# Bidirectional Mamba with attention and experts: operands of GpSimd 8 bytes apart, a second product with C on GpSimd, the skip term by ScalarE and GpSimd, ScalarE's side work in two places

## The chip, the cores and the metric

The kernel runs on one core of a Trainium2 chip. The metric is the device time of one execution in microseconds. The engines are named as in the profile: PE (TensorE), DVE (VectorE), ACT (ScalarE), POOL (GpSimd), SP (SyncE, which issues the DMAs).

## The reference

The input `x` has 8 batches of 12 x 64 tokens of 256 features. Two layers follow; each runs four Mamba directions (row order and column order, each forward and backward), then a graph attention and a mixture of eight experts come once. One direction computes, for 512 channels and 16 states over 768 tokens:

```
def step(h, t):
    d_t, B_t, C_t, x_t = t
    dA = exp(d_t[..., None] * A)
    h = dA * h + (d_t * x_t)[..., None] * B_t[:, None, :]
    y = einsum('bds,bs->bd', h, C_t)
    return (h, y)
...
return swapaxes(ys, 0, 1) + xc * Dpar
```

`xc * Dpar` is the skip term. `xc` is the convolved and SiLU-ed input, `d` (delta) is a softplus; the result is multiplied by `silu(z)` and projected back to 256 features. A backward stage also closes with a layer norm.

## The kernel before

The Mamba part runs as 2 layers x 4 stages x 16 chunks, 128 rounds in all. A chunk is half a sequence (384 tokens) of one batch; the 512 channels lie as 4 blocks of 128 partitions, so most tiles are 128 x (4 x 384). Stages 1 and 3 of a layer are the backward ones. In a round every engine works on the current chunk (`cur`) and, beside it, prepares the next (`nxt`), convolves the one after (`nn`) and closes the previous one (`prv`). The order of each engine's instructions is written out by hand: for each of the 16 states `s` the engine functions look up in tables (`PE_STEP`, `ACT_OUT`, ...) which side work stands at that state.

A state takes this path. POOL multiplies `du` by `B`, which a DMA has spread over the partitions in `b_wide`, into one of three `dbx` buffers (L570). ACT makes the decay factors, four of them, each into one of two PSUM banks (L930), so it is at most two scans ahead. DVE scans `hs` from both, four scans for one state (L1048). DVE then multiplies the 1536 elements of `hs` by `C`, which PE has widened into `c_bank` (L602), into `hc` (L994); PE adds `hc` into the PSUM tile `y_bank` with an identity matmul (L612). The product of state s - 1 stands behind the first scan of state s. `hs` and `hc` have two buffers each, so a product has to be done before the scan of two states later, and an addition before the product of two states later.

For state 1 (`POOL_C`) it is POOL that multiplies by `C`, from a tile `c_wide` loaded by DMA (L509); DVE waits for it ahead of state 3. The skip term is begun on PE: `begin_y` (L623) multiplies `xc` by diagonal matrices (`skip_diag`, set once a stage by POOL, L485) into `y_bank`, before any state is added. At the end of the chunk DVE gates `y_bank` with `sz` (L1000), behind the second scan of state 1 of the next round.

Side work that the change touches: POOL's two additions to `tmp` (L526, called T1 below), `delta` (L531) and `du` (L536) at states 8, 10, 11, 12, the subtractions of `low` (L517) and the normalisation (L544, L550, L554); PE's `low` matmul (L681) and the step matmuls (L690) that ACT reads with Abs and Relu (L849, L850); ACT's seeds of the convolution (L817), its reads of the output projection (L894), square (L899), the affine pair (L908). ACT does nearly all of it in one place, behind the first decay factor of a state.

Of the kernel before, what the change touches and what calls it, by code (L numbers as in the profile page):

```python
# [29 lines left out]
SLOTS = 4  # L30
PARTS = (64, 0, 32)
# [4 lines left out]
PE_SKIP, PE_LOW = 1, 2  # L36
# [3 lines left out]
PE_C_FIRST = range(2, 10)  # L40
PE_X = {1: (0,), 7: (1,), 8: (2,), 9: (3,)}
# [13 lines left out]
ACT_HALO = 14  # L55

POOL_C = 1
# [3 lines left out]
POOL_TAPS, POOL_SKIP, POOL_ROWS = 3, 7, 11  # L61
# [100 lines left out]
def mamba(nc, X, ident, eps5, w):  # L162
    with ExitStack() as ctx:
        def sb(name, shape, dt=F32):
            return ctx.enter_context(nc.sbuf_tensor(name, shape, dt))

        def sem(name, per, ahead=4):
# [21 lines left out]
        skip_diag = sb("skip_diag", [P, MC, P])  # L189
# [3 lines left out]
        xc = sb("xc", [P, 2, MC, HALF])  # L193
# [3 lines left out]
        tmp = sb("tmp", [P, MC, HALF])  # L197
# [11 lines left out]
        fwd_in = sb("fwd_in", [P, KC, HALF])  # L209
        res_in = sb("res_in", [P, KC, HALF])  # L210
# [25 lines left out]
        Y, SKIPPED = DS + 1, 1  # L236
# [7 lines left out]
        skip_set = sem("skip_set", 1)  # L244
# [29 lines left out]
        c_loaded = sem("c_loaded", 16)  # L274
        c_ready = sem("c_ready", DS - 1)
        cmul_done = sem("cmul_done", DS - 1)
        pool_cmul_done = sem("pool_cmul_done", 1)
        y_added = sem("y_added", Y)
# [70 lines left out]

        def vector_products(s):  # L350
            return s - 1 if s > POOL_C else s

# [10 lines left out]
        def _(sp):  # L363
# [39 lines left out]
            def load_c(ch):  # L403
                wait_apart(sp, pool_cmul_done, ch.g, 0, passed)
                sp.dma_start(c_wide[:, :], b_dram[ch.half, DS + POOL_C].partition_broadcast(P)
                             ).then_inc(c_loaded.sem, 16)
# [30 lines left out]
            def round_(cur, nxt, nn, prv):  # L437
                if prv is not None:
                    bring(prv)
                for s in range(DS):  # L440
                    if cur.first and s == (SP_OUT if prv is not None else 0):
                        load_w_out(cur)
                    if s == 0:
                        load_c(cur)
                    if s + SLOTS < DS:
                        load_b(cur, s + SLOTS)
                    if prv is not None and s == SP_FWD:
                        keep_fwd(prv)
                    if s == SP_B:
                        store_b(nxt)  # L450
                    if s + SLOTS >= DS:
                        load_b(nxt, s + SLOTS - DS)
                if prv is not None:
                    keep_res(prv)
                if cur.first:
                    wait_apart(sp, close_free, cur.g, 0, passed)
                    wait_apart(sp, weights_loaded, cur.stage, 16 * NW, passed)
                    load_weights(cur.l, cur.st + 1) if cur.st < STAGES - 1 else load_weights(NL - 1, 0)
# [11 lines left out]
        def _(pool):  # L470
# [23 lines left out]
            def set_skip(ch):  # L494
                pool.wait_ge(weights_loaded.sem, weights_loaded.at(ch.stage, 16 * NW))
                pool.wait_ge(y_added.sem, y_added.at(ch.g - 1, SKIPPED))
                diagonal(skip_diag[:, :, :], skip[:, ch.back], MC).then_inc(skip_set.sem, 1)
# [7 lines left out]
            def times_c(ch):  # L505
                pool.wait_ge(c_loaded.sem, c_loaded.at(ch.g, 16))
                pool.wait_ge(scan_done.sem, scan_done.at(ch.g, MC * (POOL_C + 1)))
                pool.wait_ge(y_added.sem, y_added.at(ch.g, 0))
                nc.gpsimd.tensor_tensor(hc[:, POOL_C % 2], hs[:, POOL_C % 2, :, 1:], wide(c_wide[:, :]), ALU.mult  # L509
                                        ).then_inc(pool_cmul_done.sem, 1)  # L510
# [46 lines left out]
            def start(c0, c1):  # L557
                set_taps(c0)
                set_skip(c0)
                for s in range(DS):  # L560
                    prepare(s, c0)

            def round_(cur, nxt, nn, prv):
                g = cur.g
                pool.wait_ge(du_ready.sem, du_ready.at(g, 1))
                for s in range(DS):
# [5 lines left out]
                    if s == POOL_C + 2:  # L572
                        times_c(cur)
# [7 lines left out]
                    if nxt.first and s == POOL_SKIP:  # L581
                        set_skip(nxt)
# [8 lines left out]
        def _(pe):  # L591
# [4 lines left out]
            def widen_c(ch, s):  # L596
                if s == 0:
                    pe.wait_ge(split_step.sem, split_step.at(ch.g, 5))
                if s == POOL_C:
                    return  # L600
# [4 lines left out]
            def add_state(ch, s):  # L605
                if s == POOL_C:
                    pe.wait_ge(pool_cmul_done.sem, pool_cmul_done.at(ch.g, 1))
                else:
                    pe.wait_ge(cmul_done.sem, cmul_done.at(ch.g, vector_products(s + 1)))
                flat = hc[:, s % 2].rearrange("p m n -> p (m n)")  # L610
                for c in range(0, MC * HALF, 512):
                    last = nc.tensor.matmul(y_bank[:, c:c + 512], ident[:, :], flat[:, c:c + 512],  # L612
                                            start=False, stop=(s == DS - 1), skip_group_check=True)
                last.then_inc(y_added.sem, 1)

            def begin_y(ch):
                pe.wait_ge(skip_set.sem, skip_set.at(ch.stage, 1))
                pe.wait_ge(xc_ready.sem, xc_ready.at(ch.g, 1))
                pe.wait_ge(yg_ready.sem, yg_ready.at(ch.g, 0))
                for m in range(MC):  # L620
                    cuts = [m * HALF] + [c for c in range(0, MC * HALF, 512) if m * HALF < c < (m + 1) * HALF] + [(m + 1) * HALF]
                    for c0, c1 in zip(cuts, cuts[1:]):
                        last = nc.tensor.matmul(y_bank[:, c0:c1], skip_diag[:, m, :],  # L623
                                                xc[:, ch.half, m, c0 - m * HALF:c1 - m * HALF],
                                                start=(c0 % 512 == 0), stop=False, skip_group_check=True)
# [100 lines left out]
            def beside(s, cur, nxt, nn, prv):  # L726
                if prv is not None and s in PE_OUT:
                    close(s, prv)
                if nxt is not None:
                    prepare(s, nxt, prv)  # L730
                convolve(s, nn, nxt, prv)
# [11 lines left out]
            def round_(cur, nxt, nn, prv):  # L743
                for s in range(DS):
                    if s in PE_C_FIRST:
                        widen_c(cur, s)
                    beside(s, cur, nxt, nn, prv)
                    if s == PE_SKIP:
                        begin_y(cur)
                    if s not in PE_C_FIRST:  # L750
                        widen_c(cur, s)
                    if s > 0:
                        add_state(cur, s - 1)
                    elif prv is not None:
                        add_state(prv, DS - 1)
# [9 lines left out]
        def _(act):  # L765
# [14 lines left out]
            def take_x(s, ch):  # L780
# [16 lines left out]
                if s in ACT_CONV:  # L797
                    m = ACT_CONV[s]
                    if m == 0:
                        act.wait_ge(y_added.sem, y_added.at(g - 2, SKIPPED))  # L800
# [25 lines left out]

            def keep_low(ch):
# [8 lines left out]
            def prepare(s, ch):  # L836
# [6 lines left out]
                for m in ACT_STEP.get(s, ()):  # L843
                    if m == 0:
                        act.wait_ge(delta_ready.sem, delta_ready.at(g, 0))
                        act.wait_ge(weights_loaded.sem, weights_loaded.at(ch.stage, 16 * NW))
                        act.wait_ge(a_ready.sem, a_ready.at(g - 1, 0))
                    act.wait_ge(step_made.sem, step_made.at(g, m + 1))
                    nc.scalar.activation(delta[:, half, m, :], STEP[m], ACT.Abs, bias=step_bias[:, back, m:m + 1])  # L849
                    nc.scalar.activation(tmp[:, m, :], STEP[m], ACT.Relu, bias=step_bias[:, back, m:m + 1]  # L850
                                         ).then_inc(step_read.sem, 1)
# [7 lines left out]
                if s == ACT_LN:  # L859
                    act.wait_ge(w_ready.sem, w_ready.at(g, 1))  # L860
                    act.wait_ge(relu_step.sem, relu_step.at(g, 1))
                    nc.scalar.activation(du[:, half], delta[:, half], ACT.Ln).then_inc(ln_ready.sem, 1)
                if s == ACT_V:
                    act.wait_ge(ln_ready.sem, ln_ready.at(g, 1))
                    nc.scalar.activation(delta[:, half], delta[:, half], ACT.Identity, bias=1.0, scale=-1.0
                                         ).then_inc(v_ready.sem, 1)

# [17 lines left out]
            def close(s, ch):  # L885
                if not ch.back and s in ACT_OUT:
# [7 lines left out]
                    nc.scalar.copy(fo[:, k, :], OUT[k]).then_inc(close_free.sem, 1 if k < KC - 1 else 1 + CLOSE - KC)  # L894
                if not ch.back:
                    return
                if s == ACT_SQUARE:
                    act.wait_ge(close_free.sem, close_free.at(ch.g, KC))
                    nc.scalar.activation(sq[:, :, :], fo[:, :, :], ACT.Square).then_inc(sq_ready.sem, 1)  # L899
# [11 lines left out]
            def start(c0, c1):  # L911
# [4 lines left out]
                for s in range(DS):  # L916
# [6 lines left out]
                    prepare(s, c0)  # L923
                    if s == DS - 1:
# [8 lines left out]
            def round_(cur, nxt, nn, prv):  # L933
# [3 lines left out]
                for s in range(DS):  # L937
                    for c in range(MC):
# [4 lines left out]
                        if c == (3 if s == ACT_SILU else 0):  # L943
# [22 lines left out]
                        if c == 1 and s == ACT_LOW:  # L966
                            keep_low(nxt)
# [10 lines left out]
            def end(ch, after):  # L978
                for m in (2, 3):
                    read_z(after, m)  # L980
                for s in range(DS):
                    close(s, ch)

# [3 lines left out]
        def _(dve):  # L987
            def times_c(ch, s):
                if s == POOL_C:
# [3 lines left out]
                dve.wait_ge(y_added.sem, y_added.at(ch.g, s - 1 if s < 2 else s))  # L993
# [3 lines left out]
            def gate_y(ch):  # L997
                dve.wait_ge(y_added.sem, y_added.at(ch.g, Y))
# [30 lines left out]
            def round_(cur, nxt, nn, prv):  # L1029
                g = cur.g  # L1030
                for s in range(DS):
# [6 lines left out]
                    if s == POOL_C + 2:  # L1038
                        dve.wait_ge(pool_cmul_done.sem, pool_cmul_done.at(g, 1))
                    dve.wait_ge(cmul_done.sem, cmul_done.at(g, vector_products(s - 1)))  # L1040
                    for c in range(MC):
# [9 lines left out]
                        if c == (1 if s == DVE_GATE else 0):  # L1051
# [637 lines left out]
```

## Time and profile before

| what | us |
| --- | --- |
| median of 3 runs | 12257.89 (12256.46 to 12258.31) |
| the profiled execution | 12257.91 |
| its span | 12256.1 |
| PE busy | 11274.9 (92%) |
| DVE busy | 11099.0 (91%) |
| POOL busy | 9688.1 (79%) |
| ACT busy | 8460.2 (69%) |

The first scan starts at 134.7 us and the last at 10825.4: the Mamba part is 87% of the span. In the profile a group's "busy" counts overlapping time once and its mean is the duration of one instruction, so instructions that follow each other start a little closer together than their duration says. "Idle before, <-releaser" is the time that the engine stood idle ahead of an instruction and what ended it. The profile's own line numbers are used throughout.

### The profile page before, as it was taken

The page shows a single profiled execution, that of the slowest core. Times are in us where ns is not written, and L with a number is a line of the kernel's source. Part 1 is how long each engine was busy: PE and PEld are TensorE (multiplying, and loading weights), DVE is VectorE, ACT ScalarE, POOL GpSimd, SP SyncE. Part 2 cuts the span into 40 slices and gives each one's busy share as a digit, 9 for nine tenths or more (in the row PEclk, how much of TensorE's full clock was granted, in tenths as well). Part 3 has the DMA queues.
Part 4 walks back from the last instruction along what each step waited for, and adds up shares of the span by engine and source line. Part 5 has one row for each costly group of instructions (what it writes and reads, how often), then busy time and mean ns, then how long its engine had stood idle before and what let it go on. Part 6 is the DMA issues. An engine that isn't in the chain of part 4 may idle for free. (4 is left out here: it accounts for less than half of the span.)

```text
span 12256.1 us, 147114 instructions
## 1 busy us (share of the span) xinstructions
PE 11274.9 (92%) x31734; PEld 5645.2 (46%) x31734; DVE 11099.0 (91%) x11556; ACT 8460.2 (69%) x16133; POOL 9688.1 (79%) x3157
## 2 busy tenths in 40 slices
PE   7999999999999999989999999999999999976899
PEld 3444444444444444444444444444444444444577
DVE  6999999999999999999999999999999999955333
ACT  6777777777777777777777777777777777731232
POOL 5888989998988999988888899998888999930000
PEclk9999999999999999999999999999999999987999
DMA  2111111111111111111111111111111111110000
GB/s 60 47 46 47 47 55 52 48 52 54 46 48 45 54 53 51 49 51 50 46 46 47 53 52 52 49 56 48 46 47 47 55 53 52 48 33 0 4 8 10
DMA packets 427594, 553.53 MB, mean 45 GB/s; under 512 B 87456, under 2 KB 407888, under 8 KB 426720
## 3 DMA queue, kind: packets, MB, share of 16 engines
q1 hardware_dynamic: 426720, 544.23, 15.0%
q8 instruction: 261, 4.28, 0.1%
q14 instruction: 613, 5.02, 0.1%
HBM read 493.68 MB, written 50.38 MB: 44 GB/s over the span
## 5 line engine op out<-in xcount | busy, mean ns | idle before, releaser
L570 POOL TENSOR_TENSOR dbx<-du,b_wide 128x1536 f32<-128x1536 f32 x2048 | 7038.4, 3449 | 727.7 <-DVE hs L1048 720.3
L1048 DVE TENSOR_TENSOR_SCAN hs<-a_bank,dbx 128x384 f32<-128x384 f32 (+1 forms) x7936 | 6967.5, 936 | 249.1 <-ACT a_bank L930 218.1
L930 ACT ACTIVATE a_bank<-delta,decay 128x384 f32<-128x384 f32 x7936 | 4497.8, 582 | 2262.7 <-DVE hs L1048 2223.9
L612 PE MATMUL y_bank<-hc,ident 128*128 128x512 f32 x12288 | 5650.3, 596 | 0.0
L612 PEld LDWEIGHTS y_bank<-hc,ident 128*128 128x128 f32 x12288 | 2286.2, 190 | 2517.0 <-issue 2278.0
L994 DVE TENSOR_TENSOR hc<-hs,c_bank 128x1536 f32<-128x1536 f32 x1920 | 3315.5, 1727 | 1.1 <-PE c_bank L602 0.8
L632 PE MATMUL prep_bank<-X,w_in 128*128 128x384 f32 x4144 | 1499.7, 495 | 209.9 <-DVE hs L1048 190.0
L668 PE MATMUL prep_bank<-xin,tap_diag 128*128 128x384 f32 x3120 | 1114.0, 493 | 60.5 <-ACT prep_bank L817 53.4
L632 PEld LDWEIGHTS prep_bank<-X,w_in 128*128 128x128 f32 x4144 | 749.1, 190 | 808.9 <-DVE hs L1048 274.6
L602 PE MATMUL c_bank<-bc_parts,pick 112*128 112x384 bf16 x1920 | 634.3, 330 | 396.2 <-DVE hc L994 392.5
L526 POOL TENSOR_TENSOR tmp<-tmp,du 128x1536 f32<-128x1536 f32 x258 | 889.6, 3448 | 8.6 <-ACT du L855 6.9
L668 PEld LDWEIGHTS prep_bank<-xin,tap_diag 128*128 128x128 f32 x3120 | 575.5, 189 | 651.6 <-ACT prep_bank L817 234.3
L602 PEld LDWEIGHTS c_bank<-bc_parts,pick 112*128 112x128 bf16 x1920 | 185.8, 97 | 1145.1 <-DVE hc L994 965.9
L713 PE MATMUL prep_bank<-sz,w_out 128*128 128x384 f32 x2048 | 702.5, 486 | 3.8 <-issue 3.8
L509 POOL TENSOR_TENSOR hc<-hs,c_wide 128x1536 f32<-128x1536 f32 x128 | 405.8, 3171 | 312.3 <-DVE hs L1048 312.3
L1418 POOL TENSOR_TENSOR held<-X,n 128x768 f32<-128x768 f32 x16 | 29.3, 1831 | 713.2 <-DVE n L1569 713.2
L1644 DVE SCALAR_TENSOR_TENSOR acc<-y_out,weight,acc 128x256 f32<-128x256 f32 x384 | 162.2, 478 | 467.5 <-PE y_out L1485 467.5
L713 PEld LDWEIGHTS prep_bank<-sz,w_out 128*128 128x128 f32 x2048 | 374.8, 189 | 233.4 <-issue 28.2
L1412 POOL MEMSET moe_mean_w<- 128x128 f32 x1 | 0.2, 204 | 587.2 <-POOLq L1079 587.2
L690 PE MATMUL prep_bank<-low,w_step 16*128 16x384 f32 x1032 | 402.0, 508 | 56.7 <-ACT xin L790 55.2
L536 POOL TENSOR_TENSOR du<-delta,xc 128x1536 f32<-128x1536 f32 x129 | 445.3, 3452 | 0.1
L531 POOL TENSOR_TENSOR delta<-delta,tmp 128x1536 f32<-128x1536 f32 x129 | 445.3, 3452 | 0.1
(166 smaller groups left out, 9731.7 us busy)
## 6 DMA issues: line engine op xcount, KB each, us to landing
b_wide<-bc_scratch SPq DMA_DIRECT2D x2052, 192.0 KB, 3.0
c_wide<-bc_scratch SPq DMA_DIRECT2D x128, 192.0 KB, 3.6
fwd_scratch<-fo SPq DMA_DIRECT2D x64, 384.0 KB, 2.5
fwd_in<-fwd_scratch SPq DMA_DIRECT2D x64, 384.0 KB, 3.4
res_scratch<-fo SPq DMA_DIRECT2D x32, 384.0 KB, 2.9
res_in<-res_scratch SPq DMA_DIRECT2D x32, 384.0 KB, 3.9
w_in<-in_L_conv_in_proj SPq DMA_DIRECT2D x9, 1024.0 KB, 5.6
bc_scratch<-low SPq DMA_DIRECT2D x129, 48.0 KB, 2.6
```

What stands on the lines that cost most here:

```text
L526: nc.gpsimd.tensor_tensor(tmp[:, :, :], tmp[:, :, :], du[:, half], ALU.add).then_inc(relu_step.sem, 1)
L531: nc.gpsimd.tensor_tensor(delta[:, half], delta[:, half], tmp[:, :, :], ALU.add).then_inc(delta_ready.sem, 1)
L536: nc.gpsimd.tensor_tensor(du[:, half], delta[:, half], xc[:, half], ALU.mult).then_inc(du_ready.sem, 1)
L570: nc.gpsimd.tensor_tensor(dbx_buffer(cur, s)[:, :, 1:], du[:, cur.half], wide(b_wide[:, s % SLOTS, :]), ALU.mult).then_inc(dbx_ready.sem, 1)
L602: nc.tensor.matmul(c_bank[:, 0:HALF], pick[:, s:s + 1].broadcast_to([NLOW, P]), bc_parts[:, ch.half, :], start=True, stop=True).then_inc(c ...
L612: last = nc.tensor.matmul(y_bank[:, c:c + 512], ident[:, :], flat[:, c:c + 512], start=False, stop=(s == DS - 1), skip_group_check=True)
L632: last = nc.tensor.matmul(to, w_in[:, ch.back, k, m * P:(m + 1) * P], rhs, start=(k == 0), stop=(k == KC - 1))
L668: last = nc.tensor.matmul(CONV[m], tap_diag[:, tap - 1, m, :], xin[:, m, tap:tap + HALF], start=False, stop=(tap == DCONV - 1), skip_group ...
L713: last = nc.tensor.matmul(OUT[k], w_out[:, m, k * P:(k + 1) * P], turned(ch, sz[:, ch.half, m, :]), start=(m == 0), stop=(m == MC - 1))
L930: return nc.scalar.activation(decay_bank(n)[:, 1:1 + HALF], delta[:, ch.half, c, :], ACT.Exp, scale=decay[:, ch.back, c, s:s + 1])
L994: nc.vector.tensor_tensor(hc[:, s % 2], hs[:, s % 2, :, 1:], wide(c_bank[:, 0:HALF]), ALU.mult).then_inc(cmul_done.sem, 1)
L1048: nc.vector.tensor_tensor_scan(hs[:, s % 2, c, first:], decay_bank(n)[:, first:1 + HALF], dbx_buffer(cur, s)[:, c, first:], 0.0, ALU.mult, ...
```

## The change

Tiles that POOL reads get another place: `xc`, `tmp`, `b_wide`, `fwd_in` and `res_in` start 8 bytes further, `c_wide` 12 bytes, and a row of `hs` is 388 elements long and not 385. State 11 is multiplied by C on POOL as well as state 1, with its own load into `c_wide`. The skip matmuls and `skip_diag` go; ACT makes `xc * skip` into `tmp` in states 14 and 15 (for the next chunk), and POOL adds it to state 1's product, which PE waits for. PE's addition of states 0 and 1 stands one state later, its `low` matmul one earlier. DVE's gate stands behind the third scan of state 1. ACT's side work is cut in two: output reads, square, seeds, the second step read of a state, `v` and the skip products stand behind the second decay factor.

```
+APART = 2
+HS_PITCH = 388
-PE_SKIP, PE_LOW = 1, 2
+PE_LOW = 1
+PE_X_FIRST = (1,)
+ACT_SKIP = {14: (0, 1), 15: (2, 3)}
-POOL_C = 1
+POOL_C = (1, 11)
+        def sb_apart(name, *dims):
+            size = 1
+            for d in dims:
+                size *= d
+            flat = sb(name, [P, APART + size])[:, APART:]
...
-        xc = sb("xc", [P, 2, MC, HALF])
+        xc = sb_apart("xc", 2, MC, HALF)
-        tmp = sb("tmp", [P, MC, HALF])
+        tmp = sb_apart("tmp", MC, HALF)
-        b_wide = sb("b_wide", [P, SLOTS, HALF])
-        c_wide = sb("c_wide", [P, HALF])
+        b_wide = sb_apart("b_wide", SLOTS, HALF)
+        c_wide = sb("c_wide", [P, 3 + HALF])[:, 3:]
-        hs = sb("hs", [P, 2, MC, 1 + HALF])
+        hs = sb("hs", [P, 2, MC, HS_PITCH])[:, :, :, 0:1 + HALF]
-        fwd_in = sb("fwd_in", [P, KC, HALF])
-        res_in = sb("res_in", [P, KC, HALF])
+        fwd_in = sb_apart("fwd_in", KC, HALF)
+        res_in = sb_apart("res_in", KC, HALF)
...
@@ SP
+                    for n, k in enumerate(POOL_C):
+                        if s == (k - 3 if n else 0):
+                            load_c(cur, k)
...
@@ POOL
+            def add_skip(ch):
+                k = POOL_C[0]
+                pool.wait_ge(skip_made.sem, skip_made.at(ch.g, MC))
+                pool.wait_ge(pool_cmul_done.sem, pool_cmul_done.at(ch.g, 1))
+                nc.gpsimd.tensor_tensor(hc[:, k % 2], hc[:, k % 2], tmp[:, :, :], ALU.add).then_inc(skip_added.sem, 1)
...
-                    if s == POOL_C + 2:
-                        times_c(cur)
+                    if s - 2 in POOL_C:
+                        times_c(cur, s - 2)
+                    if s - 2 == POOL_C[0]:
+                        add_skip(cur)
...
@@ PE
             def add_state(ch, s):
+                if s == POOL_C[0]:
+                    pe.wait_ge(skip_added.sem, skip_added.at(ch.g, 1))
+                elif s in POOL_C:
+                    pe.wait_ge(pool_cmul_done.sem, pool_cmul_done.at(ch.g, pool_products(s + 1)))
...
-            def begin_y(ch):
...
+                    if s == POOL_C[0] + 2:
+                        add_state(cur, s - 2)
                     beside(s, cur, nxt, nn, prv)
-                    if s == PE_SKIP:
-                        begin_y(cur)
...
+                    if s == POOL_C[0] + 1:
+                        add_state(cur, s - 2)
+                    elif s > POOL_C[0] + 1:
                         add_state(cur, s - 1)
...
@@ ACT
+            def prepare_later(s, ch):
+                g, half, back = ch.g, ch.half, ch.back
+                for m in ACT_STEP.get(s, ())[1:]:
+                    read_step(ch, m)
...
+                for m in ACT_SKIP.get(s, ()):
...
+                    nc.scalar.mul(tmp[:, m, :], xc[:, half, m, :], skip[:, back, m:m + 1]).then_inc(skip_made.sem, 1)
...
                             if prv is not None:
-                                close(s, prv)
-                            seed(s, nn, prv)
+                                normalise(s, prv)
                             prepare(s, nxt)
...
+                        if c == 1:
+                            if s == ACT_LOW:
+                                keep_low(nxt)
+                            if prv is not None:
+                                close(s, prv)
+                            seed(s, nn, prv)
+                            prepare_later(s, nxt)
...
@@ DVE
-                    if s == POOL_C + 2:
-                        dve.wait_ge(pool_cmul_done.sem, pool_cmul_done.at(g, 1))
+                    if s - 2 in POOL_C:
+                        dve.wait_ge(pool_cmul_done.sem, pool_cmul_done.at(g, pool_products(s - 1)))
...
-                        if c == (1 if s == DVE_GATE else 0):
+                        if c == (2 if s == DVE_GATE else 0):
```

## Rows read from the trace of the kernel before

**Rows 1.** Busy us of PE, PEld, DVE, ACT, POOL in one Mamba stretch; then clock.
```profile
1300.00:2300.00 1000.00, 935.15 (x2560) 449.72 (x2561) 985.17 (x975) 757.41 (x1458) 910.25 (x299) 1.00 0.17 52
```

**Rows 2.** Waits, whole run: us in total, times, longest us.
```profile
DVE hs L1048 <- ACT a_bank L930: 218.1, 382, 82.3
...
DVE hs L1048 <- POOL dbx L570: 24.9, 9, 13.9
```

**Rows 3.** DVE's timeline, backward round: start, us, line, count, [idle before].
```profile
2058.60 5.35 DVE L1048 TENSOR_TENSOR_SCAN hs<-a_bank,dbx 128x385 f32<-128x385 f32 x6
2063.87 1.73 DVE L994 TENSOR_TENSOR hc<-hs,c_bank 128x1536 f32<-128x1536 f32 x1
2065.51 3.54 DVE L1048 TENSOR_TENSOR_SCAN hs<-a_bank,dbx 128x385 f32<-128x385 f32 x4
...
2071.14 3.51 DVE L1048 TENSOR_TENSOR_SCAN hs<-a_bank,dbx 128x385 f32<-128x385 f32 x4 [0.44 <-ACT a_bank L930]
...
2092.65 3.51 DVE L1048 TENSOR_TENSOR_SCAN hs<-a_bank,dbx 128x385 f32<-128x385 f32 x4 [0.24 <-ACT a_bank L930]
...
2103.29 3.51 DVE L1048 TENSOR_TENSOR_SCAN hs<-a_bank,dbx 128x385 f32<-128x385 f32 x4 [0.39 <-ACT a_bank L930]
...
2108.36 3.50 DVE L1048 TENSOR_TENSOR_SCAN hs<-a_bank,dbx 128x385 f32<-128x385 f32 x4
2111.78 1.73 DVE L994 TENSOR_TENSOR hc<-hs,c_bank 128x1536 f32<-128x1536 f32 x1
...
2154.74 3.50 DVE L1048 TENSOR_TENSOR_SCAN hs<-a_bank,dbx 128x384 f32<-128x384 f32 x4 [0.44 <-ACT a_bank L930]
```

**Rows 4.** DVE's timeline, the waits at states 4, 6 and 7 of a forward round.
```profile
739.10 3.51 DVE L1048 TENSOR_TENSOR_SCAN hs<-a_bank,dbx 128x385 f32<-128x385 f32 x4 [0.44 <-ACT a_bank L930]
...
749.64 3.51 DVE L1048 TENSOR_TENSOR_SCAN hs<-a_bank,dbx 128x385 f32<-128x385 f32 x4 [0.32 <-ACT a_bank L930]
...
755.02 3.51 DVE L1048 TENSOR_TENSOR_SCAN hs<-a_bank,dbx 128x385 f32<-128x385 f32 x4 [0.22 <-ACT a_bank L930]
```

**Rows 5.** POOL's timeline, the same backward round.
```profile
2059.69 3.18 POOL L509 TENSOR_TENSOR hc<-hs,c_wide 128x1536 f32<-128x1536 f32 x1 [3.37 <-DVE hs L1048]
2062.82 10.24 POOL L570 TENSOR_TENSOR dbx<-du,b_wide 128x1536 f32<-128x1536 f32 x3
...
2110.01 3.48 POOL L570 TENSOR_TENSOR dbx<-du,b_wide 128x1536 f32<-128x1536 f32 x1
```

**Rows 6.** POOL's groups by shape: count, busy us, mean ns, idle before.
```profile
L570 POOL TENSOR_TENSOR dbx<-du,b_wide 128x1536 f32<-128x1536 f32 x2048 | 7038.4, 3449 | 727.7 <-DVE hs L1048 720.3 <-DMA b_wide<-bc_scratch 6.2 <-issue 1.2
...
L509 POOL TENSOR_TENSOR hc<-hs,c_wide 128x1536 f32<-128x1536 f32 x128 | 405.8, 3171 | 312.3 <-DVE hs L1048 312.3
L517 POOL TENSOR_TENSOR low<-low,bc_parts 64x384 f32<-64x384 f32 x258 | 235.6, 913 | 26.7 <-ACT bc_parts L834 26.7
L544 POOL TENSOR_TENSOR fo<-fo,fwd_in 128x768 f32<-128x768 f32 x64 | 116.3, 1818 | 46.7 <-ACT fwd_in L904 46.7
...
L485 POOL TENSOR_TENSOR tap_diag<-ident,taps 128x512 f32<-128x512 f32 x27 | 27.6, 1051 | 7.1 <-DMA w_low<-in_L_conv_x_proj 7.1
L501 POOL TENSOR_TENSOR w_out<-w_out,row_mean 128x1024 f32<-128x1024 f32 x8 | 15.1, 1892 | 0.9
```

**Rows 7.** PE's timeline, the same backward round.
```profile
2056.30 2.84 PE L623 MATMUL y_bank<-xc,skip_diag 128*128 128x384 f32 x12 [0.18 <-ACT xc L774]
...
2064.30 2.74 PE L612 MATMUL y_bank<-hc,ident 128*128 128x512 f32 x6
...
2067.63 1.55 PE L690 MATMUL prep_bank<-low,w_step 16*128 16x384 f32 x4 [0.43 <-ACT xin L790]
...
2112.56 2.10 PE L668 MATMUL prep_bank<-xin,tap_diag 128*128 128x384 f32 x6
```

**Rows 8.** ACT's group of the convolution seeds.
```profile
L817 ACT ACTIVATE prep_bank<-xin,conv_bias,taps 128x384 f32<-128x384 f32 x520 | 349.6, 672 | 8.3 <-ACT fwd_in L904 1.6
```

**Rows 9.** ACT's timeline, the first step read of that round.
```profile
2068.64 0.58 ACT L849 ACTIVATE delta<-prep_bank,step_bias 128x384 f32<-128x384 f32 x1 [0.57 <-PE prep_bank L690]
```

More of the change, by code:

```diff
@@ L558, in start @@
                 set_taps(c0)
-                set_skip(c0)
                 for s in range(DS):
@@ L612, in add_state @@
                     last = nc.tensor.matmul(y_bank[:, c:c + 512], ident[:, :], flat[:, c:c + 512],
-                                            start=False, stop=(s == DS - 1), skip_group_check=True)
-                last.then_inc(y_added.sem, 1)
-            def begin_y(ch):
[L617 to L625, printed above, removed]
+                                            start=(s == 0), stop=(s == DS - 1))
                 last.then_inc(y_added.sem, 1)
@@ L825, in read_z, with read_step @@
                 nc.scalar.copy(by_time(to) if ch.blk == 1 else to, projected(ch, ZP[m])).then_inc(z_read.sem, 1)
+            def read_step(ch, m):
+                g, half, back = ch.g, ch.half, ch.back
+                if m == 0:
+                    act.wait_ge(skip_added.sem, skip_added.at(g - 1, 1))
+                    act.wait_ge(delta_ready.sem, delta_ready.at(g, 0))
+                    act.wait_ge(weights_loaded.sem, weights_loaded.at(ch.stage, 16 * NW))
+                    act.wait_ge(a_ready.sem, a_ready.at(g - 1, 0))
+                act.wait_ge(step_made.sem, step_made.at(g, m + 1))
+                nc.scalar.activation(delta[:, half, m, :], STEP[m], ACT.Abs, bias=step_bias[:, back, m:m + 1])
+                nc.scalar.activation(tmp[:, m, :], STEP[m], ACT.Relu, bias=step_bias[:, back, m:m + 1]
+                                     ).then_inc(step_read.sem, 1)
             def keep_low(ch):
@@ L842, in prepare @@
                         nc.scalar.copy(bc_parts[rows, half, :], low[rows, :]).then_inc(split_step.sem, 1)
[L843 to L851, printed above, removed]
+                for m in ACT_STEP.get(s, ())[:1]:
+                    read_step(ch, m)
                 if s == ACT_U:
@@ L862, in prepare @@
                     nc.scalar.activation(du[:, half], delta[:, half], ACT.Ln).then_inc(ln_ready.sem, 1)
+            def prepare_later(s, ch):
+                g, half, back = ch.g, ch.half, ch.back
+                for m in ACT_STEP.get(s, ())[1:]:
+                    read_step(ch, m)
                 if s == ACT_V:
@@ L894, in close, with normalise @@
                     nc.scalar.copy(fo[:, k, :], OUT[k]).then_inc(close_free.sem, 1 if k < KC - 1 else 1 + CLOSE - KC)
+                if ch.back and s == ACT_SQUARE:
+                    act.wait_ge(close_free.sem, close_free.at(ch.g, KC))
+                    nc.scalar.activation(sq[:, :, :], fo[:, :, :], ACT.Square).then_inc(sq_ready.sem, 1)
+            def normalise(s, ch):
                 if not ch.back:
                     return
[L897 to L899 removed]
                 if s == ACT_RSTD:
```

80 lines of the change are left out of this document (41 added, 39 removed).

## The prediction

> **What bounds the kernel now.** I began with the page's busy shares, in which VectorE (DVE) and TensorE (PE) stand above 90%, and then took a stretch inside the Mamba part alone: there DVE is busy 985 of 1000 us, PE 935, POOL 910 and ScalarE (ACT) 757 [rows 1]. So DVE sets the pace there. The waits view confirms it: in the whole run DVE's scans waited 218.1 us for ACT's decay factors, 82.3 us of that in one piece at the start, and 24.9 us for POOL [rows 2]. The rest, 135.8 us over 128 rounds, is 1.06 us a round. A round is 83.60 us in a backward stage (2071.14 to 2154.74, the same instruction one round later) [rows 3].
>
> The reader has to see two things in DVE's timeline. A state is one scan, one product with C, three scans; a product costs 2065.51 - 2063.87 = 1.64 us from start to start, a scan (2111.78 - 2108.36) / 4 = 0.855 [rows 3]. And the waits sit at fixed places: 0.44 us at state 4, 0.24 at state 8 and 0.39 at state 10 of a backward round, 1.07 together [rows 3]; forward rounds show 0.44 at state 4 too, and 0.32 and 0.22 at states 6 and 7, 0.98 together [rows 4].
>
> **Part 1: state 11's product leaves DVE.** 128 products at 1.64 us: -210 us if nothing takes their place. On DVE the state-12 stretch shrinks from 5.07 to 3.42 us. PE is spared one widening matmul.
>
> **Part 2: POOL's duration per operation.** POOL gets two more 1536-element operations a round (product 11, skip add). It now issues 21 such, 3.41 us apart (10.24 us for three) [rows 5], two of 0.9 us and in backward rounds two of 1.8 us [rows 6]: about 73.4 us, 77 in backward rounds. With 23 at 3.41 it would need 80.2 and 83.8 us, against the 81 to 82 us that DVE would want. So everything hangs on what the 8 bytes do. The trace has no pair of inputs 8 bytes apart everywhere, so I bound it. Above: no gain, 3449 ns. Below: when the second input stands still (tap_diag 1051 ns for 512, w_out 1892 ns for 1024) an element costs (1892 - 1051)/512 = 1.64 ns, against (3449 - 1818)/768 = 2.12 for two moving inputs [rows 6]; at 1.64 a 1536-element operation takes 1892 + 512 x 1.64 = 2733 ns. That the relative position counts is seen in two rows: the C product takes 3171 ns, and it is the one whose hs rows have a pitch of 385 elements, so that its four rows stand at four different offsets (0, 4, 8, 12 bytes) to c_wide, where the other inputs keep one offset; and the bf16 input of `low` gives 1.9 ns an element, midway [rows 6]. The four rows save 278 ns. If all three non-zero offsets save alike, 8 bytes saves 93 ns a row: 3079. If 4 and 12 save half of what 8 does, 8 saves 139 a row: 3449 - 556 = 2893. I take 2893 ns, 2.85 from start to start, in the middle of both ends and derived from the nearest row. The ends kept are 2.70 and 3.41.
>
> The Trainium skill speaks against this part: "GPSIMD Engine Reference", section 3.1, puts a two-input operation at about 2.6 cycles an element and calls it a floor of the shared read port. By that rule the offset buys nothing, which is rival A below; the 1.97 cycles that 1.64 ns make at that page's 1.2 GHz, and the 3171 ns row, do not fit a floor of that height. The same skill's "SBUF — State Buffer", specifications table, has lines of 16 bytes, by which 8 bytes would put the two inputs half a line apart; no row here shows it directly.
>
> With 2.85 POOL needs 23 x 2.85 + 1.8 = 67.4 us (about 70.5 backward), far below DVE. What remains are places in the order:
> - State 4. POOL does product 1, the skip add and dbx(4) in one run, starting 0.23 us after state 1's scans end (2059.46, from 2058.60 + 0.86; POOL starts at 2059.69) [rows 3, 5]. DVE wants dbx(4) at 2068.1 (65.51 + 3 x 0.86), 8.64 us after. 0.23 + 3 x 2.85 + 0.1 = 8.9: 0.2 to 0.3 us late. The limit is 2.77 us an operation.
> - State 13. DVE must not scan it before product 11 is done. State 11's scans end at 2110.93 (2108.36 + 3 x 0.855) [rows 3], state 13 would start 3.42 later; product 11 takes 0.23 + 2.85 = 3.1: in time, if POOL is free by then. Now dbx(13) starts at 2110.01 [rows 5]; it stands at the end of an unbroken run (from dbx(10) on: T1, delta and du among six operations, each 0.56 shorter then), held only by state 10's scans at 2105.9, so dbx(13) is done near 2109.5 and POOL stands ready.
>
> **Part 3: the skip term.** PE's twelve skip matmuls go (2.84 us, 2.67 to the next start) [rows 7]: PE has spare time, nothing on DVE. ACT gets four scaled copies of 384 elements in states 14 and 15. Their nearest row is the seed, 672 ns, some 0.6 from start to start [rows 8]: 2.5 us a round on an engine with over 15 us to spare. ACT's room inside a state: the first factor may start when the scan before last ends, 0.855 before DVE's first scan of the state; the second is wanted 0.855 + 1.64 = 2.50 after it; the two take 1.1 of these 3.35 us, so about 2.1 to 2.2 are free for side work, and in the same way about 2.4 in total before the third. State 14 then holds 0.9 + 1.2 us, state 15 the same: hidden.
>
> PE must now wait for the skip add before it adds state 1, and adds it ahead of the step matmuls. Queued behind that wait: step matmuls, hence ACT's Abs and Relu, hence the decay factors of state 4. Now: state 1 added at 2064.30, step matmuls at 2067.63, ACT reads at 2068.64 after waiting 0.57, DVE waits 0.44 [rows 3, 7, 9]. After: the C matmul of state 3 comes first and needs product 2, done at 2065.5, so the add runs about 2065.9 to 2068.5 (skip add done at 2065.4, not the later one), steps start at 2068.5, ACT reads from 2069.5. Since only one pair is read ahead of the second decay factor it is ready at about 2071.05, as now (0.44 us); the second pair makes the third factor late by 0.5. So 0.9 us at state 4 in place of 0.44, and POOL's 0.25 lies inside it. PE's own lateness (1 us) is gone by state 6; the low matmul, moved to state 1, is done before it is wanted.
>
> **Part 4: ACT's side work in two.** The waits at states 6 and 7 (forward), 8 and 10 (backward) come where side work over 2.1 us stands ahead of the second factor. Split, the largest first piece is 1.9 us: these waits, 0.54 and 0.63 us, go. New ones: state 12 has no product, so ACT has 1 us less; copy 1 and seed 2 (about 1.0 us) make a factor 0.15 late. State 13, backward only: the affine pair (1.3 us) now waits for POOL's normalisation behind product 11 and for PE's convolution (2112.56 now, 1.9 us long) [rows 7]; second and third factor together 0.6 late. PE's C matmuls of 12 to 15, stepped on from 2112.56 at some 2.0 us a convolution and 2.6 an added state (durations 2.10 and 2.74 less the overlap) [rows 7], then come 0.05 to 0.6 us before they are wanted: no wait, but little room.
>
> **Sum.** Forward: -1.64 - 0.98 + 0.9 + 0.15 = -1.57 us a round. Backward: -1.64 - 1.07 + 0.9 + 0.15 + 0.6 = -1.06. 64 x 1.57 + 64 x 1.06 = 168 us. The prologue has a chain of five POOL operations ahead of the first scan, each 0.56 shorter: -3 us. The second C load, set_skip gone in eight stages and the attention and expert parts: nothing (loads are 4 us transfers issued several states ahead). From the profiled execution, 12257.91 us (span 12256.1, median of the runs 12257.89), that gives 12257.9 - 171 = 12087, say **12085 us**.
>
> **Rivals.** A, slower: POOL stays at 3.41. Then at state 4 it is late by 0.23 + 10.23 + 0.1 - 8.64 = 1.9 us, and product 11, behind dbx(13) which ends at 2113.4 now [rows 5], ends at 2116.8 where DVE wants state 13 at 2114.35: 2.5 us. 4.4 us, less the 1.64 removed and some 0.8 of today's waits that hide behind it: +2.0 a round, 12510 us. It turns slower than before near 3.3 us an operation. For it: nearly all POOL rows stand at 3449. Against: the 3171 row. 10%.
> B: the offset gives only what the C product shows now, 3.13 from start to start. State 4 is 1.1 us late, state 13 by 0.35, and the normalisation behind it by 0.3 more: about 0.65 us a round is left, 12175 us. 17%.
> C: ACT's split works better than I count, and the waits at 4, 12 and 13 are a third of mine: about 2.2 us a round, 11975 us. Against: the chain add, step, read is serial in the rows. 8%.
> D: PE's C matmuls of states 12 to 15 are late, by more than 1.3 us a round, the gain is given back: no change, 12258 us. 4%.
> The forecast keeps 61%, its own range 12030 to 12140.
>
> **How the numbers follow.** The range 12015 to 12195 holds the forecast, B, and half of the way to C. Less than 0.2% (25 us) is what a measurement of this kernel could not tell from no change. Faster: forecast, B, C, 86%. Same: D, 4%. Slower: A, 10%.
>
> **What would show it.** POOL's dbx and T1 groups at 2850 to 2950 ns (A: 3450; B: 3170), the product on hs the same; DVE's products 1792 with 1727 ns each; DVE waits of about 0.4 and 0.5 us at state 4 and none at 6, 7, 8, 10; POOL's idle time above 10 us a round. A row that shows DVE waiting for dbx by over 1 us at state 4, or for the product of state 11 at state 13, would make the forecast wrong on the slow side; DVE products waiting for c_bank would be D.

## The result and the profile after

The changed kernel takes 12325.48 us (median of 5 runs, 12322.17 to 12333.68) against 12257.14 us before (5 runs, 12253.8 to 12258.31): a ratio of 1.0057, 95% interval 1.0042 to 1.0072. It is slower by 68 us, where 172 us less were forecast. The profiled execution took 12333.68 us (span 12331.9).

The page, part 1, of the changed kernel:

```profile
PE 11148.6 (90%) x30070; PEld 5470.9 (44%) x30070; DVE 10907.3 (88%) x11428; ACT 8698.9 (71%) x16649; POOL 8978.8 (73%) x3404
```

DVE has less work, and idles more. The stretch that answers to [rows 1]:

```profile
1300.00:2300.00 1000.00, 913.48 (x2367) 426.66 (x2368) 955.31 (x952) 769.94 (x1485) 835.18 (x318) 0.97 0.18 53
```

DVE is busy 955 of 1000 us where it was 985, and the granted PE clock is 0.97 where it was 1.00. What DVE waits for, from the waits view of the changed kernel (in total us, times, longest), beside [rows 2]:

```profile
DVE hs L1085 <- ACT a_bank L962: 244.4, 306, 85.0
...
DVE hc L1031 <- PE y_bank L632: 129.1, 113, 1.7
...
DVE hs L1085 <- POOL dbx L586: 109.9, 127, 13.4
```

The second row is new: a product of DVE waits for PE, because PE has not yet added what stands in the `hc` buffer. It comes 113 times in 128 rounds. DVE's timeline shows where; it answers to [rows 3], from state 3 to state 4 of a backward round (start, us, line, count, idle before):

```profile
2071.50 1.73 DVE L1031 TENSOR_TENSOR hc<-hs,c_bank 128x1536 f32<-128x1536 f32 x1
2073.15 2.65 DVE L1085 TENSOR_TENSOR_SCAN hs<-a_bank,dbx 128x385 f32<-128x385 f32 x3
2076.33 0.96 DVE L1085 TENSOR_TENSOR_SCAN hs<-a_bank,dbx 128x385 f32<-128x385 f32 x1 [0.54 <-POOL dbx L586]
2078.88 1.75 DVE L1031 TENSOR_TENSOR hc<-hs,c_bank 128x1536 f32<-128x1536 f32 x1 [1.59 <-PE y_bank L632]
2081.27 0.96 DVE L1085 TENSOR_TENSOR_SCAN hs<-a_bank,dbx 128x385 f32<-128x385 f32 x1 [0.64 <-ACT a_bank L962]
2082.71 2.66 DVE L1085 TENSOR_TENSOR_SCAN hs<-a_bank,dbx 128x385 f32<-128x385 f32 x3 [0.48 <-ACT a_bank L962]
```

0.54 + 1.59 + 0.64 + 0.48 = 3.25 us of waits at state 4, where 0.44 stood before and 0.9 was forecast. In a forward round (from 736.82 us) they are 0.54, 0.63, 0.64 and 0.49, 2.30 together. PE's timeline of the backward round, against [rows 7], gives the reason:

```profile
2064.05 2.83 PE L689 MATMUL prep_bank<-xc,w_low 128*112 128x384 f32 x8 [0.23 <-ACT xc L787]
2066.73 0.33 PE L618 MATMUL c_bank<-bc_parts,pick 112*128 112x384 bf16 x1
2066.89 2.74 PE L632 MATMUL y_bank<-hc,ident 128*128 128x512 f32 x6
2073.29 0.50 PE L618 MATMUL c_bank<-bc_parts,pick 112*128 112x384 bf16 x1 [3.66 <-DVE hc L1031]
2073.58 5.19 PE L632 MATMUL y_bank<-hc,ident 128*128 128x512 f32 x6
2078.70 1.55 PE L698 MATMUL prep_bank<-low,w_step 16*128 16x384 f32 x4
2080.18 2.84 PE L632 MATMUL y_bank<-hc,ident 128*128 128x512 f32 x6
```

The same six matmuls take 2.74 us and then, behind 3.66 us of idleness, 5.19. It is so in nearly every round: between 1000 and 10000 us PE's timeline has 106 of these gaps (3.65 to 4.01 us), and 98 of the additions behind them take over 3 us, most of them about 4.4 or 5.2. The windows view of the changed kernel says what differs (start:end and length, busy us and instructions of PE, PEld, DVE, ACT, POOL, then the granted PE clock, DMA share, GB/s):

```profile
2066.90:2069.60 2.70, 2.70 (x7) 0.94 (x6) 2.70 (x4) 2.11 (x5) 2.20 (x1) 1.00 0.00 0
2069.60:2073.20 3.60, 0.03 (x1) 0.00 (x0) 3.60 (x5) 2.61 (x7) 3.46 (x2) 0.79 0.00 0
2073.30:2078.70 5.40, 5.40 (x7) 1.95 (x7) 3.46 (x4) 1.57 (x4) 5.40 (x3) 0.52 0.10 34
2078.70:2088.00 9.30, 9.30 (x25) 4.18 (x25) 8.00 (x8) 7.23 (x17) 7.00 (x4) 1.00 0.17 43
```

The clock is at its upper level (2.4 GHz) before the gap, falls inside it (0.79 on the mean), is at half of it (1.2 GHz) during nearly all of the addition of state 1 (0.52), and is up again after. This is a rule of the Trainium skill, "TensorE: Matmul & The Clock Gate", Part 1: an idle PE falls to half its clock and has to work for a while to get it back. The rows agree with it: 1.00, 0.79, 0.52 and 1.00 in this order.

POOL's groups, against [rows 6] (mean ns in the second place behind the bar):

```profile
L586 POOL TENSOR_TENSOR dbx<-du,b_wide 128x1536 f32<-128x1536 f32 x2048 | 5926.4, 2903 | 1290.5 <-DVE hs L1085 1277.4 <-DMA b_wide<-bc_scratch 11.3 <-issue 1.8
...
L526 POOL TENSOR_TENSOR hc<-hs,c_wide 128x1536 f32<-128x1536 f32 x256 | 743.2, 2903 | 511.9 <-DVE hs L1085 511.8
```

The operations of 1536 elements went from 3449 to 2903 ns; the forecast had 2893.

### The profile page after: what moved, and what is told of

It reads as the page before. It is cut to its first block and busy times, and to the rows that moved or that the text cites. A ratio compares the mean times of both kernels' runs of the same rounds, so it can differ in the third digit from the quotient of the medians.

```text
span 12331.9 us, 144742 instructions
## 1 busy us (share of the span) xinstructions
PE 11148.6 (90%) x30070; PEld 5470.9 (44%) x30070; DVE 10907.3 (88%) x11428; ACT 8698.9 (71%) x16649; POOL 8978.8 (73%) x3404
## 5 line engine op out<-in xcount | busy, mean ns | idle before, releaser
L1085 DVE TENSOR_TENSOR_SCAN hs<-a_bank,dbx 128x384 f32<-128x384 f32 (+1 forms) x7936 | 6991.1, 936 | 386.4 <-ACT a_bank L962 244.4
L586 POOL TENSOR_TENSOR dbx<-du,b_wide 128x1536 f32<-128x1536 f32 x2048 | 5926.4, 2903 | 1290.5 <-DVE hs L1085 1277.4
L962 ACT ACTIVATE a_bank<-delta,decay 128x384 f32<-128x384 f32 x7936 | 4592.7, 581 | 1873.6 <-DVE hs L1085 1823.5
L632 PE MATMUL y_bank<-hc,ident 128*128 128x512 f32 x12288 | 5889.3, 617 | 0.0
L632 PEld LDWEIGHTS y_bank<-hc,ident 128*128 128x128 f32 x12288 | 2365.9, 197 | 2617.7 <-issue 2397.4
L1031 DVE TENSOR_TENSOR hc<-hs,c_bank 128x1536 f32<-128x1536 f32 x1792 | 3098.5, 1729 | 132.0 <-PE y_bank L632 129.1
L640 PE MATMUL prep_bank<-X,w_in 128*128 128x384 f32 x4144 | 1497.7, 495 | 193.0 <-DVE hs L1085 172.4
L618 PE MATMUL c_bank<-bc_parts,pick 112*128 112x384 bf16 x1792 | 605.9, 338 | 661.5 <-DVE hc L1031 650.3
L640 PEld LDWEIGHTS prep_bank<-X,w_in 128*128 128x128 f32 x4144 | 755.6, 191 | 816.6 <-DVE hs L1085 257.9
L526 POOL TENSOR_TENSOR hc<-hs,c_wide 128x1536 f32<-128x1536 f32 x256 | 743.2, 2903 | 511.9 <-DVE hs L1085 511.8
L543 POOL TENSOR_TENSOR tmp<-tmp,du 128x1536 f32<-128x1536 f32 x258 | 750.0, 2907 | 8.6 <-ACT du L873 6.9
L848 ACT ACTIVATE delta<-prep_bank,step_bias 128x384 f32<-128x384 f32 x516 | 296.0, 574 | 455.2 <-PE prep_bank L698 455.2
L1580 ACT ACTIVATE hg<-h_bank,b 128x384 f32<-128x384 f32 x256 | 134.6, 577 | 420.0 <-PE h_bank L1513 417.6
```

The lines of the kernel that those rows point to most:

```text
L526: nc.gpsimd.tensor_tensor(hc[:, k % 2], hs[:, k % 2, :, 1:], wide(c_wide[:, :]), ALU.mult).then_inc(pool_cmul_done.sem, 1)
L543: nc.gpsimd.tensor_tensor(tmp[:, :, :], tmp[:, :, :], du[:, half], ALU.add).then_inc(relu_step.sem, 1)
L586: nc.gpsimd.tensor_tensor(dbx_buffer(cur, s)[:, :, 1:], du[:, cur.half], wide(b_wide[:, s % SLOTS, :]), ALU.mult).then_inc(dbx_ready.sem, 1)
L618: nc.tensor.matmul(c_bank[:, 0:HALF], pick[:, s:s + 1].broadcast_to([NLOW, P]), bc_parts[:, ch.half, :], start=True, stop=True).then_inc(c ...
L640: last = nc.tensor.matmul(to, w_in[:, ch.back, k, m * P:(m + 1) * P], rhs, start=(k == 0), stop=(k == KC - 1))
L962: return nc.scalar.activation(decay_bank(n)[:, 1:1 + HALF], delta[:, ch.half, c, :], ACT.Exp, scale=decay[:, ch.back, c, s:s + 1])
```

## The experiments

All times are medians; each experiment is set against runs of the kernel before on the same chip (12257 to 12260 us).

**Is it the clock, or the wait for the skip add?** Two kernels attack the gap. The first moves real work into it:

```
-PE_LOW = 1
+PE_LOW = 2
```

> The changed kernel with PE's low matmul back at state 2, as the kernel before had it. Theory 1 (the clock): in the changed kernel PE stands idle for 3.66 us ahead of state 3's C matmul, and the addition of state 1 behind it takes 5.19 us where every other takes 2.74; the low matmul at state 2 lies in that gap, so the addition should take about 2.7 us, DVE's waits around state 4 fall from 3.25 us to about 1 us a round, and the time goes from 12325 to about 12060 (12030 to 12120). Theory 2 (the wait on the skip add is what delays state 1, whatever the clock): the addition still starts when the skip add is done, low stands ahead of it, and the time stays at 12300 to 12350.

Measured: 12288.74 us (ratio 1.0024, interval 1.0014 to 1.0034). Neither number. Its PE timeline, from state 1's X matmuls (L640) on, shows why:

```profile
2047.43 1.56 PE L640 MATMUL prep_bank<-X,w_in 128*128 128x384 f32 x4 [1.30 <-DVE hs L1085]
2051.59 0.41 PE L618 MATMUL c_bank<-bc_parts,pick 112*128 112x384 bf16 x1 [2.60 <-DVE hc L1031]
2051.87 4.43 PE L689 MATMUL prep_bank<-xc,w_low 128*112 128x384 f32 x8
...
2060.80 0.34 PE L618 MATMUL c_bank<-bc_parts,pick 112*128 112x384 bf16 x1 [1.92 <-DVE hc L1031]
2060.97 2.74 PE L632 MATMUL y_bank<-hc,ident 128*128 128x512 f32 x6
```

The 1.30 us stand in the changed kernel too; the gap of 3.66 us only split, into 2.60 and 1.92. The low matmuls took the slow clock (4.43 us for what takes 2.83 in the changed kernel), state 0 is added behind them, and the product of state 2 waits 2.23 us for that in this round. The addition of state 1 is back at 2.74 us, as theory 1 has it. My expectation was wrong in that moving work out of one place opens a gap there. The time of this run does not tell the theories apart.

The second kernel leaves the order alone and fills the gap with work that adds zero:

```
+FILL = 3
...
                 for s in range(DS):
+                    if s == POOL_C[0] + 2:
+                        for _ in range(FILL):
+                            nc.tensor.matmul(y_bank[:, 0:512], zeros[:, :], w_in[:, cur.back, 0, 0:512],
+                                             start=False, stop=False, skip_group_check=True)
                     if s in PE_C_FIRST:
                         widen_c(cur, s)
```

> The changed kernel with its order kept, and three fp32 matmuls of 512 columns with zero weights added into the y tile in PE's gap ahead of state 3 (they add zero, some 2.6 us of work for PE). Theory 1 (the clock): no instruction is moved, only the idle time is filled, so the addition of state 1 takes 2.7 us again and the time is 12040 to 12120. Theory 2 (the wait on the skip add): extra work cannot help, the time stays at 12325 or rises.

Measured: 12091.55 us, ratio 0.9864 (0.9849 to 0.9879). More work for PE, nothing taken away, and 234 us less than the changed kernel. PE's timeline of this kernel:

```profile
2023.73 2.74 PE L761 MATMUL y_bank<-w_in,zeros 128*128 128x512 f32 x6
2027.55 0.34 PE L621 MATMUL c_bank<-bc_parts,pick 112*128 112x384 bf16 x1 [1.08 <-DVE hc L1038]
2027.72 2.78 PE L635 MATMUL y_bank<-hc,ident 128*128 128x512 f32 x6
```

The addition of state 1 is back at 2.78 us. The whole group of additions is busy 5651.4 us against 5889.3 in the changed kernel. What that is worth in time is read from DVE, which sets the pace: its products' wait for PE (129.1 us) is gone, and its scans' wait for ACT falls from 244.4 to 148.5 us, 225 of the 234 us. The theory of the skip add alone falls: the skip add still ends as late as product 2 (2027.60 against 2027.50 us in this round), PE still waits for it, and the 234 us are gone.

**How much filling is enough?** One zero matmul in place of three (`FILL = 1`).

> The changed kernel with one zero matmul in PE's gap ahead of state 3, not three: about 0.85 us of work, so a gap of 2.8 us stays. Theory 1 (the clock falls with a long gap and the addition pays): either the gap is now short enough and the time is near 12091 as with three, or the addition is slow in a part of the rounds and the time lies between 12091 and 12325. With theory 2 (something other than idleness slows the addition, and three matmuls helped in another way) one matmul would bring nothing: 12325.

Measured: 12216.14 us (ratio 0.9964, 0.9950 to 0.9977), between the two, as theory 1 allows. Two rounds that follow each other in its PE timeline:

```profile
2046.23 0.34 PE L621 MATMUL c_bank<-bc_parts,pick 112*128 112x384 bf16 x1 [2.80 <-DVE hc L1038]
2046.40 4.48 PE L635 MATMUL y_bank<-hc,ident 128*128 128x512 f32 x6
...
2130.65 0.34 PE L621 MATMUL c_bank<-bc_parts,pick 112*128 112x384 bf16 x1 [2.88 <-DVE hc L1038]
2130.82 2.74 PE L635 MATMUL y_bank<-hc,ident 128*128 128x512 f32 x6
```

Nearly the same gap (2.80 and 2.88 us), one addition slow and one not; DVE's product waits 0.76 us for PE in the first round and not at all in the second. Between 1000 and 10000 us 70 of 107 rounds have an addition of over 3 us behind this gap (gaps of 2.80 to 3.15 us) and 37 have not (2.80 to 2.89), and the waits view counts 67 waits of a product for PE there. So inside one kernel the slow addition and the wait come and go together, and the length of the gap alone does not decide.

**The offsets alone.** The kernel before with the new places of the tiles (`APART = 2`, `HS_PITCH = 388`, `c_wide` 12 bytes further), nothing else.

> The kernel before with the new places of the tiles alone (8 bytes, hs pitch 388), same work and order. Both theories: POOL's 1536-element operations take 2903 ns and not 3449, POOL's idle time grows by about 11 us a round, DVE still sets the pace, and the time is the same within 0.2% (12235 to 12265). If DVE slowed POOL or POOL slowed DVE through the memory, scans or products would change from 936 and 1727 ns: not expected.

Measured: 12229.1 us, ratio 0.9977 (0.9967 to 0.9986). POOL's dbx group has 2903 ns and its idle time ahead of dbx rises from 727.7 to 1982.6 us; DVE's scans and products keep their 936 and 1727 ns. The 29 us are a little more than I called the same. The Mamba part's last scan starts 22 us earlier; 7 us of this are shorter waits for dbx, 17.8 us in all instead of 24.9. Where the rest lies I did not settle.

**The changed kernel without the offsets** (every tile at its old place).

> The changed kernel with every tile at its old place (no 8 bytes, hs pitch 385), so with both products, the skip add and the new order. POOL back at 3449 ns (3171 for the products). Then product 1, skip add and dbx(4) take 0.2 + 3.1 + 3.4 + 3.4 us where DVE gives them 8.6, and state 13 waits for product 11: 12500 to 12750 us by both theories. If it came out at 12325 as the changed kernel, POOL's speed would not matter at all.

Measured: 12983.08 us, ratio 1.0592 (1.0576 to 1.0608). Worse than expected; its waits view has what rival A named:

```profile
DVE hs L1085 <- POOL hc L526: 408.9, 121, 4.8
...
DVE hs L1085 <- POOL dbx L586: 260.6, 129, 14.2
```

In its DVE timeline state 13 waits 3.14 us for product 11, where rival A had 2.5, and state 4 waits 1.61 for dbx (1.90 in the next round), where it had 1.9. So POOL's faster operations are what carries the change, at 658 us, and without them rival A would have come true with interest. A part of the 658 us is the clock once more: PE's additions are busy 6034.0 us here against 5889.3, and the granted clock over the span is 0.952 against 0.960. No run takes that part by itself.

**What the place of the second input does.** A kernel with POOL alone.

> No part of the reference is computed; blank output. POOL alone multiplies two 128x1536 fp32 tiles, 12 times for each of six places of the second input: 0, 4, 8, 12, 16 and 24 bytes further than the first; then with the result 8 bytes further. Hypothesis A (a period of 16 bytes): 0 and 16 take 3430 to 3450 ns, 8 and 24 take 2903, 4 and 12 about (4 x 3171 - 3449 - 2903) / 2 = 3166. Hypothesis B (all unequal places save alike): 4, 8, 12, 24 alike. Where the result lies makes no difference in either. If DVE's work beside it mattered, the numbers here would be lower than in the kernels.

The groups of its 12 operations each (the mean is the number ahead of the second bar):

```profile
L1710 POOL TENSOR_TENSOR shifted<-left,right_zero 128x1536 f32<-128x1536 f32 x12 | 41.2, 3437 | 0.9
L1698 POOL TENSOR_TENSOR result<-left,right_twelve 128x1536 f32<-128x1536 f32 x12 | 41.0, 3417 | 0.9
L1686 POOL TENSOR_TENSOR result<-left,right_zero 128x1536 f32<-128x1536 f32 x12 | 41.0, 3415 | 0.9
L1702 POOL TENSOR_TENSOR result<-left,right_sixteen 128x1536 f32<-128x1536 f32 x12 | 41.0, 3415 | 0.9
L1694 POOL TENSOR_TENSOR result<-left,right_eight 128x1536 f32<-128x1536 f32 x12 | 34.9, 2905 | 0.9
L1714 POOL TENSOR_TENSOR shifted<-left,right_eight 128x1536 f32<-128x1536 f32 x12 | 34.9, 2905 | 0.9
L1706 POOL TENSOR_TENSOR result<-left,right_twentyfour 128x1536 f32<-128x1536 f32 x12 | 34.8, 2902 | 0.9
L1690 POOL TENSOR_TENSOR result<-left,right_four 128x1536 f32<-128x1536 f32 x12 | 34.8, 2902 | 0.9
```

The pattern repeats after 16 bytes (0 as 16, 8 as 24), but neither hypothesis fits: 4 bytes are as good as 8, and 12 are as bad as 0. A result 8 bytes further (`shifted`) changes nothing with the second input at 8 (2905 ns) and adds 22 ns with it at 0 (3437 against 3415): next to the 510 ns of the inputs' places it hardly matters.

**The product without the skip change.** The kernel before with the offsets and product 11 on POOL; the skip term stays on PE.

```
-POOL_C = 1
+POOL_C = (1, 11)
```
(with `load_c`, `times_c` and the semaphore counts of the change)

> The kernel before with the 8-byte places and state 11's product on POOL, and nothing else: the skip term stays on PE, ACT's side work in one place. Theory 1 (the removed product is worth its 1.64 us a round as long as PE is not left idle): PE keeps its skip matmuls between states 0 and 1, no addition is slow, DVE's waits stay near 1.1 us a round with a few tenths at state 12; 12229 less 128 x 1.4 gives about 12050 (12020 to 12090). Theory 2 (a second product on POOL has a price of its own, behind the one that the clock took): 12150 or more, with DVE waiting for POOL at state 13.

Measured: 12129.3 us, ratio 0.9892 (0.9877 to 0.9908). The additions are busy 5649.0 us, as in the kernel before (5650.3), and there is no wait for POOL at state 13, as theory 1 has it, but the time is 79 us above its number. The rest sits with ACT; the DVE timeline of a backward round around states 12 and 13:

```profile
2084.35 3.51 DVE L1063 TENSOR_TENSOR_SCAN hs<-a_bank,dbx 128x385 f32<-128x385 f32 x4 [0.43 <-ACT a_bank L945]
2090.14 3.51 DVE L1063 TENSOR_TENSOR_SCAN hs<-a_bank,dbx 128x385 f32<-128x385 f32 x4 [0.64 <-ACT a_bank L945]
```

With ACT's side work in one place the short state costs 1.07 us here, of the 1.64 that it saves; I had put a few tenths.

**The same with ACT's side work in two** (`close`, `seed`, the second step read and `v` behind the second factor, as in the change).

> As the run before it, with ACT's side work cut in two as in the changed kernel. Theory: the waits at states 6 and 7 (forward, 0.54 us) and 8 and 10 (backward, 0.63 us) go, that at state 4 stays or grows by up to 0.3, so 30 to 70 us less than the run before it: 11970 to 12030. Rival: the split only moves the waits to a later place (PE's convolutions get their seeds later), and the time is that of the run before it within 20 us.

Measured: **11964.5 us**, ratio 0.9758 (0.9744 to 0.9771), the fastest kernel of the study, 293 us under the kernel before and 361 under the changed one. The split is worth 165 us here, beside a second product on POOL, not 30 to 70: DVE's waits for ACT between 1000 and 10000 us fall from 196.5 to 21.3 us, those at states 4 and 12 included. DVE is at its limit again:

```profile
1300.00:2300.00 1000.00, 952.85 (x2610) 461.12 (x2611) 992.90 (x992) 777.53 (x1495) 832.46 (x316) 1.00 0.19 55
```

**One product more.** The same with `POOL_C = (1, 5, 11)`.

> The fastest version so far (second product on POOL, 8-byte places, ACT split, skip on PE; 11964 us) with state 5's product on POOL too. POOL has the time (23 operations at 2.86 us, about 68 of 81 us). DVE loses another 1.64 us a round; in state 6, which then has no product, ACT's exponential (1.4 us) stands ahead of the second factor and makes it about 1.0 us late. Theory: 0.6 us a round, 128 x 0.6 = 77: about 11885 (11850 to 11930). Rival: the wait takes all of it back, 11950 to 11980; or PE, with one state 1.64 us shorter, becomes the bound in states 10 to 15.

Measured: 12023.28 us, 59 us slower than with two. ACT's wait came nearly as computed (0.83 us at state 6, about 1.0 said), but two more came with it, which I had not looked for: POOL, with one operation more ahead, is late with product 11, and ACT after it.

```profile
2035.01 2.66 DVE L1080 TENSOR_TENSOR_SCAN hs<-a_bank,dbx 128x385 f32<-128x385 f32 x3 [0.83 <-ACT a_bank L957]
2067.99 0.96 DVE L1080 TENSOR_TENSOR_SCAN hs<-a_bank,dbx 128x385 f32<-128x385 f32 x1 [0.48 <-POOL hc L524]
2071.22 3.77 DVE L1080 TENSOR_TENSOR_SCAN hs<-a_bank,dbx 128x385 f32<-128x385 f32 x4 [0.62 <-ACT a_bank L957]
```

1.93 us of waits in this round, for 1.64 us of work.

## Why the prediction was wrong

The step that failed is in part 3: "PE's twelve skip matmuls go ...: PE has spare time, nothing on DVE", and the addition of state 1 "about 2065.9 to 2068.5". The start was right to some tenths: in the changed kernel product 2 ends at 2073.23 us and the skip add, forecast to end 0.1 before it, at 2073.35; the addition starts at 2073.58. Its length was taken from rows in which PE works without a pause, 2.6 us, and it was 5.1. Two things left PE nothing to do between the addition of state 0 and product 2. The skip matmuls are gone from state 1, and the addition of state 1, which the kernel before starts at 2064.30, ahead of the end of product 2 [rows 3, 7], now stands behind product 2. No run tells how much of the gap of 3.66 us each of them makes. The prediction has no gap in its working, only "PE has spare time". The clock was in the rows (1.00 in [rows 1]), and I took it as a thing that holds. In the kernel before PE is seldom idle for long: between 1000 and 10000 us only 5 waits for a product of DVE last over 2.5 us, and 3 of the additions behind them are slow there too. No rival had this term.

The price follows the chain that the prediction drew, step by step: addition 2.5 us later, product 3 late (1.59 us, new), step matmuls, Abs and Relu, second and third factor (0.64 and 0.48 instead of 0.44 and 0.5). With the gap filled and nothing else touched the time is 12091.55, 6.5 us from the 12085 of the forecast. That closeness is in part luck, as two misses cancel. Without the skip term's move (places, product 11, split) the working comes to -230 us, and the runs gave -293. The move itself was put at 0.46 us a round, 59 us, and cost 127 with the gap filled. The other steps:

- **Part 1.** Products cost 1729 ns and are 1792. The duration is right; the removal is worth about half of its 1.64 us if ACT's work stays in one place (12229 to 12129 us, 0.78 a round), and removal and split together are worth 2.07 a round (12229 to 11964 us). The split without the removal was not run, so how the 2.07 divide is not shown.
- **Part 2.** 2903 ns against 2893. The number was right and the reasoning behind it was not: I halved the saving at 4 and 12 bytes, and the chip saves all at 4 and nothing at 12. The mean of the two is the same, so the row that I drew it from could not show the difference. State 4's wait for dbx: 0.54 us, forecast 0.25. State 13 did not wait for product 11.
- **Part 2, the page.** The Trainium skill's "GPSIMD Engine Reference", section 3.1, has 2.6 cycles as a floor of two inputs. 2903 ns for 1536 elements is 1.89 ns an element and, at that page's 1.2 GHz, 2.27 cycles; 3449 ns is 2.69. The measurement decides: 2.6 cycles are no floor here; they are near what the slow places cost.
- **Part 3, the skip term's own price.** Filled kernel against the version with the skip on PE (and with PE's order and DVE's gate as before), 12091.55 to 11964.5: 127 us, 0.99 a round. DVE's waits in that filled kernel are 0.53 for dbx(4) and 0.39 for the third factor at state 4, 0.92 together. I had 0.9 in place of 0.44; but in the version with the skip on PE the split takes away the 0.44 as well, so that the whole 0.9 is the price of the move. Moving the skip term off PE therefore loses even without the clock; the sum hid that by adding it up together with part 4's gain.
- **Part 4.** The waits at states 6, 7, 8 and 10 are gone, as said. At state 13 the changed kernel waits 0.57 us in one backward round and 0.32 in the next (0.6 said). PE's C matmuls came in time.
- **Rival A** had the right places and too low a price: 12983 in place of 12510 us. The waits for POOL in that backward round are 1.61 and 3.14 us, 4.75 where it had 4.4; behind them come 0.22 us for PE and 0.63, 0.48 and 0.69 us for ACT's factors, 2.0 us together, for which it had nothing and of which it even took 0.8 off. That makes 6.8 us a round where it had 4.4.

What stays open: 22 us in the Mamba part from the offsets alone, of which 7 are accounted for; what beside the length of a gap decides whether the clock falls; and what the split is worth without a second product on POOL.

## What to carry to other kernels

Before taking work off an engine that is not the bound, look at what is left there: if it is PE, and the gap in front of its next instruction grows, that instruction is to be priced at the lower clock as well, and at the chain behind it. Cheap work that adds zero is a test for this (12091.55 us), and leaving the useful work where it was did better here (11964.5 us). Moving other work into the gap only moved the gap (12288.74 us). For POOL's two-input operations try the place of the second input at 4 and 8 bytes from the first: 16% of their time lay there.

## What was not expected of the hardware

- PE at the half clock for one addition in nearly every round, 5.19 us in place of 2.74, behind a gap of 3.66 us with 5.6 us of matmuls without a pause ahead of it; with gaps of 2.80 and 2.88 us in one kernel one addition was slow and one was not.
- POOL's fp32 multiplication of 128x1536: 3415 to 3417 ns with the second input 0, 12 or 16 bytes further than the first, 2902 to 2905 ns with 4, 8 or 24. With the other engines at work beside it, it takes 3449 and 2903 ns in the kernels: 34 ns more at the slow place, nothing at the fast one.
